# Storing four weight sums instead of three in a fast-multiplication feed-forward block

### What is the reference?

```python
# x: (2, 16384, 1024); w_gate, w_up: (3072, 1024) int; w_down: (1024, 3072) int
xn = layernorm(x)
u = xn_as(32, 2048, 1024) @ W_in.T + b_in
# h[t] = exp(lambda_log) * h[t-1] + gamma * u[t], along each sequence
s = h @ W_out.T + b_out + xn
gate = xn @ (w_gate / 127).T
up = xn @ (w_up / 127).T
f = (silu(gate) * up) @ (w_down / 127).T
out = x + s * silu(f)
```

### Which lines change?

The slots of a weight buffer are put in another order, so that the four sums lie side by side. In the first tile GpSimd makes `S4` right behind `S3`, once VectorE has made `S2`, and all four sums are stored. In the later tiles one DMA of 1 MB loads the four sums where one of 768 KB loaded three; it waits for P3 of the group two before instead of P7. GpSimd's fourth sum of the later tiles, its semaphore and TensorE's wait for it are gone.

```diff
-A11, S2, S1, S3, A12, A22, S4 = range(7)
+A11, S2, S1, S3, S4, A12, A22 = range(7)
...
-    sums_h = nc.dram_tensor("sums", [NG * 128, 3 * SLOT], F16).ap()
+    sums_h = nc.dram_tensor("sums", [NG * 128, 4 * SLOT], F16).ap()
...
             product(pa, A12, b21, False)
-            eng.wait_ge(s_s4, G - NG + 1)
             eng.wait_ge(s_d, n_d(G, D_U4))
             product(pp5, S4, b22, False)
...
             eng.dma_start(sums_h[g * 128:(g + 1) * 128, :],
-                          slot(g, S2, 3)).then_inc(s_st[g % 2], 16)
+                          slot(g, S2, 4)).then_inc(s_st[g % 2], 16)
...
             if G - 2 >= NG:
-                eng.wait_ge(s_p, n_p(G - 2, P7))
-                eng.wait_ge(s_s4, G - 2 - NG + 1)
+                eng.wait_ge(s_p, n_p(G - 2, P3))
             else:
                 eng.wait_ge(s_st[q], 16 * (NG // 2))
-            eng.dma_start(slot(G, S2, 3), sums_h[rows, :]).then_inc(s_ws[q], 16)
+            eng.dma_start(slot(G, S2, 4), sums_h[rows, :]).then_inc(s_ws[q], 16)
...
             eng.wait_ge(s_w1[g % NFIRST], n_w1(g))
-            eng.tensor_sub(slot(G, S3), first(g, F_A11), first(g, F_A21)).then_inc(s_sp, 1)
+            eng.tensor_sub(slot(G, S3), first(g, F_A11), first(g, F_A21))
+            eng.wait_ge(s_sd, g + 1)
+            eng.tensor_sub(slot(G, S4), first(g, F_A12), slot(G, S2)).then_inc(s_sp, 1)
...
-        def fourth_sum(G):
-            eng.wait_ge(s_ws[G % 2], n_w(G))
-            eng.wait_ge(s_wb[G % 2], n_w(G))
-            eng.tensor_sub(slot(G, S4), slot(G, A12), slot(G, S2)).then_inc(s_s4, 1)
...
-            if g + 1 < NG:
-                fourth_sum(G + 1)
...
-            if k < NT:
-                fourth_sum(grp(k + 1, 0))
```

### Where does the old version spend its time?

How to read it: one execution, slowest core, us unless ns; L and a number is a source line. 1 busy time by engine, 2 the same in 40 slices (tenths; PEclk the granted TensorE clock), 3 DMA queues, 4 the chain that set the end, 5 groups by cost and what they waited for, 6 DMA issues and landing times.

```text
span 1204.7 us, 22716 instructions; the slowest of 8 cores (1195.7 to 1204.7 us)
## 1 busy us (share of the span) xinstructions
PE 1167.9 (97%) x7760; PEld 757.6 (63%) x7760; DVE 611.9 (51%) x857; ACT 347.7 (29%) x661; POOL 621.9 (52%) x560
## 2 busy tenths in 40 slices
PE   3799999999999999999999999999999999999998
PEld 1345444786458854688447874488645885468843
DVE  3293843566246652566427664266624665266620
ACT  3044132331323322333313323233132333133301
POOL 2071247464546627466284663756454662746624
PEclk9999999999999999999999999999999999999999
DMA  8989661996239932499317983199523993239601
GB/s 271 237 289 251 207 171 53 262 260 179 53 115 266 255 119 70 168 257 268 79 52 223 258 238 53 53 267 262 173 53 133 259 251 114 68 114 251 197 12 59
DMA packets 80881, 208.35 MB, mean 173 GB/s; under 512 B 35712, under 2 KB 35712, under 8 KB 78208
## 3 DMA queue, kind: packets, MB, share of 16 engines
q1 hardware_dynamic: 70176, 164.12, 48.0%
q0 software_dynamic: 9728, 42.73, 11.5%
q10 hardware_dynamic: 864, 0.05, 0.0%
HBM read 177.78 MB, written 26.21 MB: 169 GB/s over the span
## 4 chain that ended last, share of the span: by engine, by line
PE 93%; DMA 5%; DVE 1%; issue 1%; DVEq 0%; ACT 0%; SPq 0%; ACTq 0%
PE pb L297 42%; PE pb L358 28%; PE pb L250 10%; PE pb L338 9%; PE pb L277 5%; DMA sums<-wbuf 3%; DMA wbuf<-sums 1%; DMA xbuf<-xe 1%; DVEq L537 0%; DVE wbuf L585 0%; DVE negmr L548 0%; ACT xnb L404 0%; DVE guT L562 0%; PE pb L224 0%; DVE xbuf L710 0%
## 5 line engine op out<-in xcount | busy, mean ns | idle before, releaser
L358 PE MATMUL pb<-wdfull,hbT 128*128 128x512 bf16 x1536 | 332.8, 379 | 0.0
L297 PE MATMUL pb<-tsum,wbuf 128*128 128x256 f16 x2688 | 320.9, 273 | 2.5 <-DMA wbuf<-sums 2.5
L297 PEld LDWEIGHTS pb<-tsum,wbuf 128*128 128x128 f16 x2688 | 262.3, 98 | 34.1 <-issue 2.7
L358 PEld LDWEIGHTS pb<-wdfull,hbT 128*128 128x128 bf16 x1536 | 150.3, 98 | 181.2
L297 PE MATMUL pb<-xnbT,wbuf 128*128 128x256 f16 x2016 | 248.8, 273 | 0.9 <-DVE u L620 0.4
L297 PEld LDWEIGHTS pb<-xnbT,wbuf 128*128 128x128 f16 x2016 | 196.6, 98 | 27.3 <-issue 3.1
L797 POOL TENSOR_TENSOR wbuf<-wbuf 128x1024 f16<-128x1024 f16 x84 | 178.4, 2124 | 46.9 <-DMA wbuf<-wgu_t 43.4
L562 DVE TENSOR_TENSOR_SCAN guT<-lam_sb,carry,guT 128x512 bf16<-128x512 f32 x64 | 89.6, 1418 | 178.9 <-ACT guT L423 178.3
L823 POOL TENSOR_TENSOR c<-c,s_sb 128x512 bf16<-128x512 bf16 x64 | 77.1, 1204 | 160.6 <-ACT c L478 155.0
L805 POOL TENSOR_TENSOR hbT<-c,silu 128x256 bf16<-128x256 f32 x84 | 56.2, 670 | 197.1 <-ACT silu L442 197.1
L442 ACT ACTIVATE silu<-c 128x256 bf16<-128x256 f32 x252 | 104.4, 414 | 127.6 <-DVE c L635 81.3
(11 more groups left out here) (69 smaller groups left out, 856.4 us busy)
## 6 DMA issues: line engine op xcount, KB each, us to landing
wbuf<-sums SPq DMA_DIRECT2D x84, 768.0 KB, 5.6
wbuf<-wgu_t SPq DMA_DIRECT2D x84, 512.0 KB, 6.1
wbuf<-wgu_t SPq DMA_DIRECT2D x84, 256.0 KB, 6.0
out<-xbuf POOLq DMA_DIRECT2D x31, 512.0 KB, 3.0
xbuf<-xe POOLq DMA_DIRECT2D x7, 2048.0 KB, 10.8
wdfull<-wgu_t SPq DMA_DIRECT2D x12, 1024.0 KB, 17.4
sums<-wbuf SPq DMA_DIRECT2D x12, 768.0 KB, 6.4
wdfull<-wd_t POOLq DMA_DIRECT2D x6, 1024.0 KB, 10.9
```

The costliest lines, as they stand in the source:

```text
L297: ins = eng.matmul(bank[:, half * 256:half * 256 + 256], w[:, half * 512 + kc * 128:half * 512 + kc * 128 + 128], rhs(kc), start=(first an ...
L358: ins = eng.matmul(pb[b][:, 0:512], hbT[:, c * T + m * 128:c * T + m * 128 + 128], wdfull[:, c * D + n * 512:c * D + n * 512 + 512], start ...
```

### What were the times without the change?

| | |
|---|---|
| time, median of 3 runs | 1207.57 us |
| the profiled execution | 1206.25 us, span 1204.7 us on its slowest core |
| TensorE busy | 1167.9 us, 97% |
| GpSimd busy | 621.9 us, 52% |
| VectorE busy | 611.9 us, 51% |
| ScalarE busy | 347.7 us, 29% |
| moved by DMA | 208.35 MB, mean 173 GB/s |

### What happened to the run time?

Change in run time: +3.9%.

| | before | after |
|---|---|---|
| time, median | 1207.29 us (4 runs) | 1257.47 us (4 runs) |
| ratio | | 1.0389, 95% interval 1.036 to 1.0419 |
| span of the profiled execution, slowest core | 1204.7 us | 1254.4 us |
| TensorE busy | 1167.9 us, 97% | 1183.0 us, 94% |
| GpSimd busy | 621.9 us | 477.8 us |

The last two lines are worked out from each core's trace: from the core's first instruction to the first projection of the second tile, and from first to last product with a weight buffer in each of the tiles two to eight, summed. Their differences, 11.5 and 31.9 us, make up the whole change of the mean core (1201.2 to 1244.5 us). On the slowest cores they are 10.3 and 39.3 us of 49.7.

A forecast was written before the change was run, and what follows sets the result against it. TensorE was taken to set the time from the second tile on, with the DMA engines close behind. 1207.6 + 4 (groups) + 2 (first tile) gave about 1213 us, range 1204 to 1248 us.

The forecast's parts named there:

- GpSimd's 178.4 us: Later tiles: the fourth sum's 84 GpSimd instructions lie off TensorE's path, so removing them brings nothing back.
- the size of a group: Later tiles: a group averages 6.18 us instead of 6.12 in ten of twelve groups of seven tiles, about 4 us.
- just fits: Later tiles: the 1 MB load lands in up to 7.5 us, within 7.9 us, if the queue holds 300 GB/s.
- the likeliest case: Later tiles: 0.06 us more a group times 70, about 4 us; within 2%: 0.74.
- The other side: Later tiles: if 272 GB/s is the limit, a group takes 6.75 us, kernel about 1252 us; over 2% slower: 0.24.
- The late start: Later tiles: sums asked for after P3 have 7.9 us, not 9.6; as follow-up rival, alone 20 to 39 us more.
- The first tile: First tile: a store a third larger, behind one more 2.1 us subtraction, holds up VectorE and TensorE, adding about 2 us.

### Why was the prediction wrong?

**The main cause.** In the tiles two to eight TensorE waits for the load of the four sums. On the slowest core it stood idle for 28.1 us in 19 waits, where the kernel before had one of 2.5, and after a long one it ran at the lower clock for some microseconds (24 products in 5.27 us instead of 2.78). On the mean core the stages of groups grew by 31.9 us, three quarters of the loss: 23.9 us of waits for loads and 7.9 us by which the same products took longer. That this is the doing of the 256 KB more that a group streams, as the changed kernel streams them, is shown by taking as many out again: with `A22` not loaded (TensorE multiplies `A12` in its place) and all else of the change kept, the stages fell from 550.7 to 522.0 us, against 518.8 before.

**What bounds the kernel.** The prediction said that TensorE sets the time in the later tiles, that the DMA engines stand close behind it, and that GpSimd's 178.4 us bring nothing back. That was right: they went, and no stage of groups became shorter (the shortest of 56 took 73.8 us before and 74.4 after).

**The step that failed: the size of a group.** The prediction said that 1 MB "just fits" into the 7.9 us between its issue and its use, if the queue holds 300 GB/s, and gave a group 6.18 us in the likeliest case, about 4 us in all; no row stood behind the 0.06 us more a group. The trace shows 31.9 us, near 0.4 us a group. The prediction took the median of a landing where the tail counts. The load had a median of 7.2 us, inside 7.9, but it took up to 10.9: on the slowest core 20 of the 70 loads of the tiles three to eight landed past 7.9, and TensorE waited for 16 of the 70. In the kernel before the longest landing of those tiles was 7.3 us with 9.6 to go, so nothing of this showed there. It also took the landing to go by size alone, 5.6 us for 768 KB and so up to 7.5 for 1 MB. With the wait back at P7, 1.7 us earlier, the same 1 MB had a median of 8.7 us and took up to 13.0, and 24 of 70 still landed past their 9.6.

**The other side came, not by the mechanism named.** The prediction's other side was a DMA limit of 272 GB/s with about 1252 us; the kernel took 1257.47. That the two are close is chance: the 1252 us leave out the first tile, and 272 GB/s is no limit: loading the same 1.75 MB a group with the fourth piece in the same 768 KB load as A12 and A22, and with the old first tile, a stage moved 297 GB/s and the kernel took 1.0024 times the time before.

**The late start was a rival and is not the main cause.** Waiting for P3 instead of P7 in the kernel before changed nothing (ratio 1.0005). With 1.75 MB a group in the form just told, and the wait at P3, the kernel took 1212.45 us. The changed kernel with its wait back at P7 still took 1252.45 us, with stages of 542.3 us. Nor is it where the sums lie: rows 10 KB apart gave 1266.12 us, and 1 MB read from the weights instead of the stored sums 1265.7 us.

**What stays open.** The same volume costs 3 us in one form and 32 in the other, and why is not shown. The forms differ in three things that no run here separates cleanly: the packets of a group (rows of 2, 6 and 6 KB against 2, 8 and 4 KB); which load brings the extra 256 KB (in the fast form the last one, which TensorE needs only at P2); and the first tile, old in both runs that stayed fast at 1.75 MB a group and new in all that were slow. With S4 moved into a load of its own, and the other sums waiting for P7, the stages still took 549.8 us, but with more packets. The new first tile with the old loads leaves the later stages at 519.0 us, and the 8 KB rows with 1.5 MB a group leave them at 522.0 us, so neither does it without the volume. The loss stands in each of the seven stages (76.2 to 81.8 us on the mean core, after 73.8 to 75.1), so if the first tile makes it, it must do so by something that lasts. The packet records do not settle it. The median packet takes 84, 159, 234 and 309 ns for 2, 4, 6 and 8 KB in every run, but means are longer. With eight rows of each load for each of the 16 engines on average, the mean times on the slowest core add up, for a group, to 5.63 and 6.02 us in the two runs that stayed fast at 1.75 MB, to 8 x (161 + 209 + 372) ns or 5.94 us in the changed kernel, and to 6.31 us with its wait back at P7. So the sum does not tell the slow from the fast.

**The first tile.** The prediction added 2 us: the first store of the sums holds up VectorE, TensorE waits 8.0 us for that, and a later and larger store makes this wait longer. The first tile cost 11.5 us on the mean core, and 9.7 us in the run that changed the first tile alone. The term was mis-sized because it counted one wait and not its followers. On the mean of the eight cores that one wait grew about as forecast, from 7.4 to 9.5 us. The rest came in terms that the sum left out: TensorE's waits for `s_sb` of VectorE went from 1.1 to 6.0 us and those for the down weights from 0 to 1.7, and its products took 171.0 us instead of 168.2, at a mean granted clock of 0.965 instead of 0.98. The stores of the sums take longer to land (7.4 us as a median, 6.4 before), and the sums two groups on wait for them. These rows tell how long VectorE waited for a store of the sums on the slowest core (line 584/585 is VectorE's sums; us, times), before and then after:

```profile
  DVE wbuf L585: 16.3, 1
```

```profile
  DVE wbuf L584: 26.2, 5
```

GpSimd waits less for the stores than before (24.2 us after 50.4), but new are 44.1 us in which it waits for VectorE's `S2`, which `S4` needs (us, times, the longest):

```profile
POOL wbuf L784 <- DVE wbuf L586: 44.1, 12, 17.5
```

### What carries over to other kernels?

Moving work from an idle engine to the DMA queue need not be free when the queue already stands at a share of 0.94. Hold the longest landings against the time to the deadline, not the median: here 20 of 70 landed past it, TensorE, which sets the time, stood still 16 times, and after a long stop its clock fell as well. Try the extra bytes alone first, in the form in which they will be loaded: here 1.75 MB a group cost the later tiles 3 us in one form and 32 us in another. Work added to a first stage is priced by the chain of stores and reused buffers behind it, here 11.5 us, and not by its own 2 us.

### What did the runs show of the hardware that was not expected?

The cores of a run do not suffer alike, and in some executions neighbours go together. In the profiled one with the changed kernel's wait back at P7, the stages took 547 to 553 us on cores 0, 1, 4 and 5 and 531 to 536 us on cores 2, 3, 6 and 7; with the 1 MB read from the weights it was 543 to 544 us on cores 2 and 3 and 566 to 574 us on cores 0, 1, 4 and 5. In the profiled execution of the changed kernel neighbours differ by as much as any two cores (543.1 and 555.1 us on cores 0 and 1, 543.8 and 559.2 on cores 6 and 7). So part of what lengthens the transfers may lie outside a core and be common to two; that is not shown. The Trainium skill, HBM Reference, Specifications (TRN2), says that the two cores of a pair share one domain's bandwidth; the first two traces agree in that pairs go together, the third does not, and no run here leaves one core of a pair idle.

The share of the DMA engines did not tell how near the limit was: 0.95 at 297 GB/s in a stage almost without loss (74.20 us), 0.87 at 261 GB/s in the stage of 83.40 us. Nor does it tell the slow from the fast over all stages: the mean is 0.89 in the changed kernel and 0.89 in the fast run with 1.75 MB a group and the late start. In the stage of 83.40 us TensorE waits 6.0 us for loads, while each load in turn waits for TensorE to free its buffer.
